# A two-layer decoder on one core: stage ends without GpSimd's drain, another router product, a combine with four places, and expert lists made earlier

## The chip, the cores and the metric

The kernel runs on one core of a Trainium2 chip, as one program in one launch. What counts is the device time of that program in microseconds. The engines are named as the profile names them: PE is TensorE's matmuls (PEld its weight loads), DVE is VectorE, ACT is ScalarE, POOL is GpSimd, SP is SyncE; a q behind a name (POOLq) means the engine's own instruction queue. Each engine has its own instruction stream, and the streams meet only at semaphores.

## The reference

The input is 2048 tokens (16 tiles of 128) of 256 numbers. Layer 0 is two attentions and a mixture of experts, layer 1 again; each ends in a layernorm of the residual sum. The change touches the two mixtures of experts. What they compute, cut from the reference:

```python
# layer 0, run for two turns (z is the residual stream, E = 8 experts, TOP_K = 2)
z_norm = _rmsnorm(z, norm_w)
scores = jax.nn.softmax(z_norm @ router_w, axis=-1)
topk_vals, topk_idx = jax.lax.top_k(scores, TOP_K)
topk_vals = topk_vals / (jnp.sum(topk_vals, axis=-1, keepdims=True) + EPS)
cw = jnp.sum(one_hot(topk_idx, E) * topk_vals[..., None], axis=-2)
for e in range(E):
    mixed = mixed + cw[:, e:e + 1] * _swiglu(z_norm, w1[e], w3[e], w2[e])   # 256 -> 512 -> 256
z = z + mixed
# layer 1, one turn, with biases, inner size 256, and a shared expert (inner size 512) for all tokens
scores = softmax(x @ gate_w.T + gate_b); the two largest scores are the weights
y = sum_e gate_e * expert_e(x);  z = silu(x @ ws1.T + bs1) * (x @ ws3.T + bs3) @ ws2.T + bs2
```

## The kernel before

Only the two chosen experts of a token are computed. The 4096 (token, expert) pairs are sorted by expert into at most 39 tiles of 128 rows (`TILES`). A mixture is two stages, and each stage is a `Block` of the program: when it ends, every engine goes through a drain instruction and then a barrier, and no engine begins the next stage earlier. GpSimd's own drain is among them. The stages follow each other so: attention 0 (Block at L588), layer 0 turn 0 route (`route_tokens`, Block at L1506) and experts (`expert_tiles`, Block at L1755), turn 1 route and experts, attention 1 (Block at L2057), layer 1 route and experts, the last of which stores the output.

**The route stage.** The tokens stand in four blocks of four tiles. In turn 1, SP first loads the expert outputs of turn 0 back in eight loads of 512 KB (L1701), two for each quarter of the tokens, into two places `G`; DVE adds them to `X` with their gates (L1709, L1712), and the loads of the third and fourth quarter wait until a place is used up. PE transposes each block (L1674), ACT and DVE copy the transposes to SBUF, and `logits` (L1339) multiplies: for each tile and each half of the 256 numbers, 128 transposed token columns are the stationary side and the 8 router columns move. The logits of all 16 tiles stand side by side in one PSUM bank, and DVE scales (layer 0, L1629) or biases (layer 1, L1631) them into `LOGIT`, subtracts the largest (L1633, L1634), ACT takes the exponential into `SCORE` (L1587), and DVE picks the two largest (L1351 to L1360). In layer 0, ACT sums squares (L1575), POOL takes the root, ACT scales `X` to `ZN` (L1584, 16 instructions), and SP stores these rows to DRAM (L1540). In turn 0, SP issues the first half of the expert weights (L1526, L1527) ahead of the stores of the rows and the second half behind them. In turn 1, POOL adds the residual, `X`+`X0` (L1566); in turn 0 it copies `X0`.

From the choice, DVE and PE build place numbers and one-hot tiles; PE's 32 index matmuls (L1688) turn these into lists. DVE computes the gates (L1371 to L1379 in layer 0), and then `IDX` (which token row each tile gathers, L1656) and `SIDX` (where the result goes, L1663). In layer 1, PE also runs the shared expert between (`shared_tensor`: first products L1490, second products L1475 and L1479), with the index matmuls behind the last of it, and DVE does the rest of the pair placing in between (`PLACE_STEPS`).

**The expert stage.** For each tile POOL gathers 128 rows by `IDX` (L1771, an indirect DMA), four tiles ahead; PE transposes (L1947), multiplies with the first weights, of which DVE makes a current copy (L1878), in L1960, then the second (L1972); ACT evacuates, and POOL scatters the result by `SIDX` (L1778). So each expert stage has 78 indirect DMAs from POOL. At the end of turn 1 and of layer 1, DVE adds the outputs up in four quarters and normalizes (L1909). In turn 1, SP loads the weights of attention 1 at the start of the stage (L1800 to L1805).

## Time and profile before

| | us |
|---|---|
| runs of the kernel before | 1516.77, 1517.29, 1510.59 (median 1516.77) |
| the profiled execution, its own time | 1512.28 |
| its span in the profile | 1510.3 |
| PE busy | 1260.1 (83%) |
| DVE, ACT, POOL busy | 803.7, 531.1, 480.9 |

The 2.0 us between span and time lie around the program's span. "Granted clock" is the TensorE clock as a share of the full one: 1.00 is 2.4 GHz and 0.50 is 1.2 GHz. A duration in a view by source line is in ns; starts are in us from the span's start. In brackets behind a row of the timeline stands how long the engine sat idle before it and what released it; `<-PEq L1755` means that the engine's own queue was held at line 1755, which is the barrier at a stage's end.

### The profile page before, as it was taken

What the parts mean: (1) busy time and instruction counts of PE and PEld (TensorE: products, weight loads), DVE (VectorE), ACT (ScalarE), POOL (GpSimd) and SP (SyncE); (2) the same over time, 40 slices, a digit from 0 to 9 for tenths busy, and PEclk for the clock granted to TensorE, in tenths of its full rate; (3) what the DMA queues carried; (4) which work ended last, traced back from release to release, by engine and by line L of the source; (5) the groups of instructions that cost most, each with busy time, mean ns of one, the idle gap of its engine ahead of it and who ended that gap; (6) DMA issues with size and microseconds to landing.
All of it is one profiled execution on the core that took longest, in us unless ns stands there. A gap on an engine that the chain in (4) does not pass through costs nothing. (4 is left out here: it accounts for less than half of the span.)

```text
span 1510.3 us, 28016 instructions
## 1 busy us (share of the span) xinstructions
PE 1260.1 (83%) x10269; PEld 1025.9 (68%) x10270; DVE 803.7 (53%) x1691; ACT 531.1 (35%) x1031; POOL 480.9 (32%) x551
## 2 busy tenths in 40 slices
PE   4779989887699999448999990899999889979990
PEld 3545555556599999447999980577777675559980
DVE  5579888853533333362333326467778834214546
ACT  1546777454122222132222220444443312104440
POOL 2354445433333332133333321021232310017751
PEclk9969999995699999658999995899999969989995
DMA  6000000006411111313111103000000051002225
GB/s 213 22 1 2 2 2 2 2 1 250 178 49 49 49 46 38 122 58 119 46 49 49 48 29 115 15 9 15 8 8 8 1 203 69 0 22 84 93 74 167
DMA packets 47110, 87.36 MB, mean 58 GB/s; under 512 B 7386, under 2 KB 30707, under 8 KB 45747
## 3 DMA queue, kind: packets, MB, share of 16 engines
q1 hardware_dynamic: 33746, 50.90, 9.6%
q0 software_dynamic: 11408, 31.74, 6.7%
q10 hardware_dynamic: 1872, 3.57, 0.6%
q8 instruction: 57, 0.93, 0.3%
q14 instruction: 27, 0.21, 0.1%
HBM read 62.47 MB, written 23.72 MB: 57 GB/s over the span
## 5 line engine op out<-in xcount | busy, mean ns | idle before, releaser
L1960 PE MATMUL psum<-ROWS_T,PLACE_G 128*128 128x128 f32 x3120 | 372.6, 277 | 0.0
L1960 PEld LDWEIGHTS psum<-ROWS_T,PLACE_G 128*128 128x128 f32 x3120 | 363.3, 194 | 0.2
L1778 POOL DMA_INDIRECT results<-YS,SIDX x117 | 121.9, 1042 | 287.8 <-ACT YS L1850 276.6
L1888 DVE TENSOR_TENSOR HH<-psum,SLT 128x512 f32<-128x512 f32 x78 | 54.0, 692 | 263.7 <-PE psum L1960 263.7
L1972 PE MATMUL psum<-WB,HH 128*128 x780 | 187.5, 380 | 0.1
L1771 POOL DMA_INDIRECT XS<-rows,IDX x117 | 117.4, 1004 | 201.4 <-POOLq L1506 138.0
L1972 PEld LDWEIGHTS psum<-WB,HH 128*128 128x128 f32 x780 | 139.4, 191 | 14.6 <-issue 0.5
L1878 DVE COPY PLACE_G<-WA 128x2048 f32 (+1 forms) x117 | 122.9, 1052 | 30.2 <-issue 28.9
L1850 ACT ACTIVATE YS<-psum 128x256 f32<-128x256 f32 x117 | 45.0, 385 | 263.4 <-PE psum L1972 263.4
L437 DVE TENSOR_REDUCE MX<-psum 128x4 f32<-128x1024 f32 (+1 forms) x96 | 112.8, 1219 | 30.8 <-PE psum L264 20.2
L1837 ACT ACTIVATE SLT<-psum 128x512 f32<-128x512 f32 x78 | 46.6, 597 | 86.6 <-PE psum L1960 86.6
L304 POOL TENSOR_SCALAR_AFFINE_SELECT PTS<-PTS 128x512 f32<-128x512 f32 x32 | 19.7, 640 | 164.7 <-ACT PTS L423 164.7
L1947 PE MATMUL psum<-IDENT,XS 128*128 128x128 f32 x234 | 46.7, 282 | 27.2 <-DMA XS<-rows,IDX 27.2
L1825 ACT ACTIVATE ROWS_T<-psum,NORMW 128x128 f32<-128x128 f32 x156 | 48.5, 366 | 53.8 <-PE psum L1947 53.7
L1947 PEld LDWEIGHTS psum<-IDENT,XS 128*128 128x128 f32 x234 | 33.1, 145 | 39.7 <-issue 22.9
L1490 PE MATMUL psum<-ZNT,W 128*128 128x512 f32 x128 | 57.7, 610 | 0.0
L712 ACT ACTIVATE PTR<-psum 128x1024 f32<-128x1024 f32 x48 | 46.7, 1028 | 24.0 <-PE psum L1036 18.2
L421 ACT ACTIVATE SHARED<-psum,PADK 128x1024 f32<-128x1024 f32 x48 | 51.0, 1126 | 2.6 <-PE psum L286 1.3
L423 ACT ACTIVATE PTS<-psum 128x1024 f32<-128x1024 f32 x48 | 45.8, 1026 | 17.4 <-PE psum L286 16.6
L1891 DVE SCALAR_TENSOR_TENSOR HH<-psum,BT,SLT 128x128 f32<-128x128 f32 x78 | 23.7, 346 | 43.6 <-PE psum L1960 43.6
L1674 PE MATMUL psum<-IDENT,X 128*128 128x128 f32 x96 | 22.4, 417 | 29.3 <-DVE X L1712 21.0
L389 ACT ACTIVATE LATE<-psum 128x512 f32<-128x512 f32 x48 | 28.6, 598 | 49.7 <-PE psum L380 31.2
(348 smaller groups left out, 2222.9 us busy)
## 6 DMA issues: line engine op xcount, KB each, us to landing
WA<-in_wa SPq DMA_DIRECT2D x8, 1024.0 KB, 9.9
PLACE_G<-results SPq DMA_DIRECT2D x16, 512.0 KB, 4.9
CT<-in_ctxT SPq DMA_DIRECT2D x16, 256.0 KB, 2.7
WB<-in_wb SPq DMA_DIRECT2D x8, 512.0 KB, 11.7
rows<-SHARED SPq DMA_DIRECT2D x8, 512.0 KB, 4.4
G<-results SPq DMA_DIRECT2D x8, 512.0 KB, 4.9
WA<-in_wa SPq DMA_DIRECT2D x8, 512.0 KB, 7.0
X<-in_x SPq DMA_DIRECT2D x8, 256.0 KB, 11.1
```

The source lines that it names most:

```text
L421: last = act.activation(dst, R.pair(name, half), ACT.Exp, bias=g.PADK[:, b, n // KC:n // KC + 1])
L437: R.drained(dve.tensor_reduce(dst, src, AX.X, ALU.max, negate=True), name, half)
L712: R.drained(act.activation(g.PTR[:, n, 2 * half:2 * half + 2, :], R.pair(("T", b, n), half), ACT.Copy), ("T", b, n), half)
L1490: last = pe.matmul(R.bank((which, n, f)), wt[:, at:at + P], g.ZNT[:, c, BT * P * n:BT * P * (n + 1)], start=(c == 0), stop=(c == KC - 1))
L1771: pool.indirect_dma_start(g.XS[:, j % XSLOTS, :], None, g.rows_dram, bass.IndirectOffsetOnAxis(ap=g.IDX[:, j:j + 1], axis=0)).then_inc(g.x ...
L1778: pool.indirect_dma_start(g.y_dram, bass.IndirectOffsetOnAxis(ap=g.SIDX[:, j:j + 1], axis=0), g.YS[:, j % XSLOTS, :], None).then_inc(g.y_s ...
L1825: last = act.activation(g.ROWS_T[:, c % 2, n, :], T[c % 2][:, P * n:P * (n + 1)], ACT.Copy, scale=g.NORMW[:, n:n + 1])
L1878: dve.tensor_copy(g.WCUR[:, c % 2, :, :].rearrange("p c n -> p (c n)"), g.WA[:, bass.ds(e, 1), :, :].rearrange("p a c n -> p (a c n)")).th ...
L1888: dve.tensor_tensor(g.HH[:, c % 2, :, :].rearrange("p f t -> p (f t)"), H3[c % 2][:, 0:FH], g.SLT[:, c % 2, :, :].rearrange("p f t -> p (f ...
L1947: last = pe.transpose(T[c % 2][:, P * n:P * (n + 1)], g.XS[:, slot, P * n:P * (n + 1)], g.IDENT[:])
L1960: last = pe.matmul(bank[:, P * f:P * (f + 1)], g.WCUR[:, c % 2, n, FH * half + P * f:FH * half + P * (f + 1)], g.ROWS_T[:, c % 2, n, :], s ...
L1972: last = pe.matmul(O[c % 2][:, 0:D], g.HH[:, c % 2, f, :], weights(g.WB, e, f, 0, D), start=(f == 0), stop=(f == FC - 1))
```

## The change

- Both stages of the mixtures end without GpSimd's drain. The two attention stages keep theirs.
- Router product: the router's 8 columns, filled up with zeros to 32, are stationary, and 512 tokens move. Each block of tokens has its own 32 columns of the array (`rows_of(b)`), so all four land in one bank. ACT copies this bank to `LGT`, PE transposes it (`token_logits`), and DVE reads the logits from there with a stride.
- In layer 0 the lists are made ahead of the gates. In layer 1 the index matmuls go ahead of the last two groups of the shared expert's second products, and DVE makes the lists ahead of the sums of these.
- The first four gathers are issued by POOL at the end of the route stage, before its barrier, when `IDX` is made and all rows are stored.
- In turn 1's route stage the outputs of turn 0 are loaded into four places, and no load waits for a place.
- Copying and adding `X0` goes to POOL's stream in the expert stage, behind the gathers of tiles 8, 12, 16 and 20. The loads of attention 1's weights wait for 8 tiles of turn 1.

```diff
-        g.RW, g.ROW = ab("RW", [P, KC, E]), ab("ROW", [P, E])
+        g.RW, g.RWN, g.ROW, g.XS = ab("RW", [P, KC, E]), ab("RWN", [P, KC, ROWS]), ab("ROW", [P, E]), ab("XS", [P, XSLOTS, D])
...
     if turn:
-        g.G = ab("G", [P, 2, 2, QT, D])
+        room = ab("ROOM", [P, 4 * QT * D])
+        g.SQUARES = room[:].rearrange("p (t d) -> p t d", t=NT)
+        g.G = room[:].rearrange("p (k n t d) -> p k n t d", k=2, n=2, t=QT)
+        later = g.NORMED.rearrange("p (k n t) d -> p k n t d", k=2, n=2)
+        g.places = [g.G[:, q, :, :, :] for q in range(2)] + [later[:, q, :, :, :] for q in range(2)]
...
-PLACE_STEPS = 8, 2
+PLACE_STEPS = 8, 3
...
-        w = g.RWN if layer == 0 else g.RW
-        for t in range(BT * b, BT * (b + 1)):
-            for c in range(KC):
-                last = pe.matmul(R.bank(("lt",))[:, E * t:E * (t + 1)], g.ZNT[:, c, P * t:P * (t + 1)], w[:, c, :], start=(c == 0), stop=(c == KC - 1))
+            pe.wait_ge(g.rwn_ready, layer + 1)
+            R.wait_free(pe, ("lg",))
+        for c in range(KC):
+            last = pe.matmul(R.bank(("lg",))[rows_of(b), :], g.RWN[:, c, :], g.ZNT[:, c, BT * P * b:BT * P * (b + 1)], start=(c == 0), stop=(c == KC - 1))
         if b == BLOCKS - 1:
-            R.filled(last, ("lt",))
+            R.filled(last, ("lg",))
+
+    def token_logits(pe):
+
+        R.wait_drained(pe, ("lg",))
+        R.wait_free(pe, ("lt",))
+        for t in range(BT):
+            last = pe.transpose(R.bank(("lt",))[:, P * t:P * (t + 1)], g.LGT[:, P * t:P * (t + 1)], g.IDENT[:])
+        R.filled(last, ("lt",))
...
+    def make_lists(dve, step):
+        first, second = (R.bank(("index", n))[:, 0:TILES] for n in range(2))
+        for n in range(2):
+            R.wait_full(dve, ("index", n))
+        step(dve.tensor_copy(g.ROW1[:], first))
+        step(dve.tensor_tensor(g.ROWS1[:], g.ROW1[:], second, ALU.add))
+        dve.tensor_scalar(g.IDX[:], g.ROWS1[:], 1.0, 0.0, ALU.subtract, ALU.max).then_inc(g.idx_ready, 1)
+
+        R.drained(dve.tensor_scalar(g.ROW1[:], first, 0.0, float(NT * P), ALU.is_equal, ALU.mult), ("index", 0))
+        R.drained(dve.scalar_tensor_tensor(g.NONE[:], g.ROWS1[:], 0.0, spare_row, ALU.is_equal, ALU.mult), ("index", 1))
+        for n in range(2):
+            R.wait_drained(dve, ("index", n))
+        step(dve.tensor_tensor(g.ROWS1[:], g.ROWS1[:], g.ROW1[:], ALU.add))
+        step(dve.scalar_tensor_tensor(g.SIDX[:], g.ROWS1[:], 1.0, g.NONE[:], ALU.subtract, ALU.add))
+
+    def lists(pe):
+
+        for n in range(2):
+            R.wait_free(pe, ("index", n))
+            pe.wait_ge(g.onehot_ready, 2 * (k - 1) + n + 1)
+            for t in range(NT):
+                last = pe.matmul(R.bank(("index", n))[:, 0:TILES], g.OS[:, n, :, t], g.OJ[:, n, :, t], start=(t == 0), stop=(t == NT - 1))
+            R.filled(last, ("index", n))
...
+            if n == BLOCKS - 1:
+                for _ in places:
+                    pass
+                make_lists(dve, step)
             if n:
                 add_output(n - 1)
...
+            if n == BLOCKS - 1:
+                lists(pe)
             if n:
                 output(n - 1)
         output(BLOCKS - 1)
 
-    with nc.Block() as block:
+    with nc.Block(no_gpsimd_drain=True) as block:
...
-                token_loads(sp, g, 0)
+                token_loads(sp, g, 0, True)
...
-            if layer == 0 and turn == 0:
-
-                pool.tensor_copy(g.X0[:], X[:]).then_inc(g.residual_ready, 1)
-            elif layer == 0:
-                for b in range(BLOCKS):
-                    tiles = slice(BT * b, BT * (b + 1))
-
-                    pool.wait_ge(g.zn_ready, (k - 1) * BLOCKS + b + 1)
-                    pool.tensor_tensor(X[:, tiles, :], X[:, tiles, :], g.X0[:, tiles, :], ALU.add).then_inc(g.residual_ready, 1)
+            pool.wait_ge(g.idx_ready, k)
+            pool.wait_ge(g.rows_stored, k * BLOCKS * 16)
+            for j in range(XSLOTS):
+                gather_rows(pool, g, j)
...
+            R.wait_full(act, ("lg",))
+            R.drained(act.activation(g.LGT[:], R.bank(("lg",)), ACT.Copy), ("lg",))
...
+            if first_load:
+                step(dve.memset(g.RWN[:], 0.0))
+                dve.wait_ge(g.router_loaded, (4 if layer == 0 else 8) * 16)
+                if layer == 0:
+                    dve.tensor_tensor(g.RWN[:, :, 0:E], g.RW[:], g.NORMW[:].unsqueeze(2).broadcast_to([P, KC, E]), ALU.mult).then_inc(g.rwn_ready, 1)
+                else:
+                    dve.tensor_copy(g.RWN[:, :, 0:E], g.RW[:]).then_inc(g.rwn_ready, 1)
...
+            by_block = [P, BLOCKS, BT, E]
+            scores = R.bank(("lt",)).rearrange("p (t b e) -> p b t e", t=BT, b=BLOCKS)[:, :, :, 0:E]
+            logit = g.LOGIT[:].rearrange("p (b t) e -> p b t e", b=BLOCKS)
             if layer == 0:
                 dve.wait_ge(g.rms_ready, k * BLOCKS)
-                R.drained(dve.tensor_tensor(g.LOGIT[:], scores, spread(g.TRSTD[:]), ALU.mult), ("lt",))
+                R.drained(dve.tensor_tensor(logit, scores, g.TRSTD[:].rearrange("p (b t) -> p b t", b=BLOCKS).unsqueeze(3).broadcast_to(by_block), ALU.mult), ("lt",))
             else:
-                R.drained(dve.tensor_tensor(g.LOGIT[:], scores, g.ROW[:].unsqueeze(1).broadcast_to(each), ALU.add), ("lt",))
+                R.drained(dve.tensor_tensor(logit, scores, g.ROW[:].unsqueeze(1).unsqueeze(1).broadcast_to(by_block), ALU.add), ("lt",))
...
-                shared_vector(dve, places)
+                shared_vector(dve, step, places)
             for _ in places:
                 pass
             if layer == 0:
+                make_lists(dve, step)
                 gates(dve, step)
...
+            token_logits(pe)
...
+def gather_rows(pool, g, j):
+    pool.indirect_dma_start(g.XS[:, j % XSLOTS, :], None, g.rows_dram, bass.IndirectOffsetOnAxis(ap=g.IDX[:, j:j + 1], axis=0)).then_inc(g.xs_loaded[j % XSLOTS], 16)
+
+
+def token_loads(sp, g, r, apart):
 
     sp.wait_ge(g.y_free, XSLOTS + (r + 1) * TILES)
     for q in range(QUARTERS):
-        if q >= 2:
+        if q >= 2 and not apart:
 
             sp.wait_ge(g.g_used, r * QUARTERS + q - 1)
         for n in range(2):
             at = (NT * n + QT * q) * P
-            sp.dma_start(g.G[:, q % 2, n, :, :], g.y_dram[at:at + QT * P, :].rearrange("(t p) d -> p t d", p=P)).then_inc(g.g_loaded[q % 2], 16)
+            sp.dma_start(g.places[q][:, n, :, :], g.y_dram[at:at + QT * P, :].rearrange("(t p) d -> p t d", p=P)).then_inc(g.g_loaded[q], 16)
...
-    dve.wait_ge(g.g_loaded[q % 2], (r * (QUARTERS // 2) + q // 2 + 1) * 32)
+    dve.wait_ge(g.g_loaded[q], (r + 1) * 32)
...
-    with nc.Block() as block:
+    with nc.Block(no_gpsimd_drain=True) as block:
...
+            def residual(q):
+
+                tiles = slice(QT * q, QT * (q + 1))
+                if turn == 0:
+                    pool.tensor_copy(g.X0[:, tiles, :], X[:, tiles, :]).then_inc(g.residual_ready, 1)
+                else:
+                    pool.tensor_tensor(X[:, tiles, :], X[:, tiles, :], g.X0[:, tiles, :], ALU.add).then_inc(g.residual_ready, 1)
+
             def gather(j):
 
-                if j >= XSLOTS:
-
-                    pool.wait_ge(g.t_full, base + j - XSLOTS + 1)
-                pool.indirect_dma_start(g.XS[:, j % XSLOTS, :], None, g.rows_dram, bass.IndirectOffsetOnAxis(ap=g.IDX[:, j:j + 1], axis=0)).then_inc(g.xs_loaded[j % XSLOTS], 16)
+                pool.wait_ge(g.t_full, base + j - XSLOTS + 1)
+                gather_rows(pool, g, j)
+                if layer == 0 and j % 4 == 0 and 8 <= j < 8 + 4 * QUARTERS:
+                    residual(j // 4 - 2)
...
-                if j < TILES:
+                if XSLOTS <= j < TILES:
                     gather(j)
...
+            if layer == 0:
+                pool.wait_ge(g.residual_ready, (turn + 1) * QUARTERS)
...
             if layer == 0 and turn == 1:
+                sp.wait_ge(g.t_full, base + 2 * XSLOTS)
                 for n in "kvqo":
...
-                token_loads(sp, g, r)
+                token_loads(sp, g, r, False)
...
+                    if layer == 0 and q == 0:
+                        dve.wait_ge(g.residual_ready, 2 * QUARTERS)
```

Line numbers differ between the two kernels. POOL at the end of turn 1's route stage, before (L1506 is the stage's end, `barrier_...` its barrier, L1771 a gather, L1778 a scatter):

```order
L1552 TENSOR_TENSOR TRSTD<-SQ,TPOW 128x4 [waits squares_ready] x4
L1566 TENSOR_TENSOR X<-X,X_0 128x1024 [waits zn_ready] x4
L1506 UNCONDITIONAL_BRANCH
L1757 UNCONDITIONAL_BRANCH [waits barrier_Pool_Activation_PE_DVE_SP_gather]
L1771 DMA XS<-rows,IDX 128x256 x4
L1771 DMA XS<-rows,IDX 128x256 [waits t_full] x3
L1778 DMA results<-YS,SIDX 4098x256 [waits y_ready]
```

and now (L1549 is the end, L1725 a gather, L1822 a scatter):

```order
L1595 TENSOR_TENSOR TRSTD<-SQ,TPOW 128x4 [waits squares_ready] x4
L1725 DMA XS<-rows,IDX 128x256 [waits rows_stored,idx_ready]
L1725 DMA XS<-rows,IDX 128x256 x3
L1549 UNCONDITIONAL_BRANCH
L1793 UNCONDITIONAL_BRANCH [waits barrier_Pool_Activation_PE_DVE_SP_gather]
L1725 DMA XS<-rows,IDX 128x256 [waits t_full] x3
L1822 DMA results<-YS,SIDX 4098x256 [waits y_ready]
L1725 DMA XS<-rows,IDX 128x256 [waits t_full]
L1822 DMA results<-YS,SIDX 4098x256 [waits y_ready]
L1725 DMA XS<-rows,IDX 128x256 [waits t_full]
L1808 TENSOR_TENSOR X<-X,X_0 128x1024
L1822 DMA results<-YS,SIDX 4098x256 [waits y_stored0,y_ready]
```

The additions to `X` have left the place ahead of the barrier for later ones between gathers and scatters, and four gathers now stand ahead of it.

PE in turn 0's route stage, before: the products of the last two blocks (L1339), then counting (L1461):

```order
L1339 MATMUL psum<-RWN,SHARED 128x8 [waits bank_drained0,bank_drained5]
L1339 MATMUL psum<-RWN,SHARED 128x8 x7
L1339 MATMUL psum<-RWN,SHARED 128x8 [waits bank_drained2,bank_drained1]
L1339 MATMUL psum<-RWN,SHARED 128x8 x7
L1461 MATMUL psum<-BOTH,TRIB 128x128 [waits bank_drained3,chosen_ready]
```

and now (products L1344, transposes of the logits L1353):

```order
L1344 MATMUL psum<-SHARED,RWN 32x512 [waits bank_drained0,bank_drained5]
L1344 MATMUL psum<-SHARED,RWN 32x512
L1344 MATMUL psum<-SHARED,RWN 32x512 [waits bank_drained2,bank_drained1]
L1344 MATMUL psum<-SHARED,RWN 32x512
L1353 MATMUL psum<-IDENT,LGT 128x128 [waits bank_drained3,bank_drained4]
L1353 MATMUL psum<-IDENT,LGT 128x128 x3
L1502 MATMUL psum<-BOTH,TRIB 128x128 [waits bank_drained4,chosen_ready]
```

Eight moving operands of 8 columns became two of 512 columns, and the transposes wait for ACT's copy.

PE at the end of layer 1's route stage, before (L1475, L1479: second products of the shared expert; L1688: index matmuls):

```order
L1479 MATMUL psum<-B_2,CWT 128x256
L1475 MATMUL psum<-W_2,HT_2 128x256 x4
L1479 MATMUL psum<-B_2,CWT 128x256
L1688 MATMUL psum<-OJ,OS 128x39 [waits onehot_ready,bank_drained0]
L1688 MATMUL psum<-OJ,OS 128x39 x15
L1688 MATMUL psum<-OJ,OS 128x39 [waits onehot_ready,bank_drained1]
L1688 MATMUL psum<-OJ,OS 128x39 x15
```

and now (L1531 first products; L1466 index matmuls; L1516, L1520 second products):

```order
L1531 MATMUL psum<-ZNT,W_2 128x512 [waits bank_drained2]
L1531 MATMUL psum<-ZNT,W_2 128x512
L1466 MATMUL psum<-OJ,OS 128x39 [waits onehot_ready,bank_drained3]
L1466 MATMUL psum<-OJ,OS 128x39 x15
L1466 MATMUL psum<-OJ,OS 128x39 [waits onehot_ready,bank_drained4]
L1466 MATMUL psum<-OJ,OS 128x39 x15
L1516 MATMUL psum<-W_2,HT_2 128x256 [waits bank_drained2,bank_drained5,bank_drained0,bank_drained4]
L1516 MATMUL psum<-W_2,HT_2 128x256 x3
L1520 MATMUL psum<-B_2,CWT 128x256
```

The index matmuls stand 40 second products (L1516 and L1520) earlier, right behind the last first products.

## Rows read from the trace of the kernel before

**Rows 1.** Stretches: us; busy PE, PEld, DVE, ACT, POOL; granted clock, DMA share, GB/s.

```profile
351.00:392.00 41.00, 24.76 (x145) 23.94 (x145) 19.82 (x64) 15.32 (x53) 10.17 (x8) 0.50 0.93 364
397.00:616.00 219.00, 216.75 (x1636) 206.58 (x1635) 72.53 (x77) 60.34 (x155) 74.56 (x76) 0.99 0.15 45
1229.80:1243.20 13.40, 13.40 (x65) 13.40 (x66) 0.00 (x0) 2.39 (x4) 0.00 (x0) 0.50 1.04 372
1243.20:1246.90 3.70, 3.70 (x6) 1.63 (x7) 3.10 (x11) 0.31 (x1) 0.00 (x0) 0.50 1.07 410
```

**Rows 2.** Drains that end the three expert stages, by source line (ns; first, last start).

```profile
L1755 SPq DRAIN  x3: 7/7/122, 391.9 to 1507.6; - x3
L1755 POOLq DRAIN  x3: 6427/7729/7731, 617.7 to 1502.4; - x3
```

**Rows 3.** GpSimd's drain that ends the first attention stage, by source line.

```profile
L588 POOLq DRAIN  x1: 991/991/991, 349.5 to 349.5; - x1
```

**Rows 4.** GpSimd's drain that ends the second attention stage, by source line.

```profile
L2057 POOLq DRAIN  x1: 803/803/803, 1220.6 to 1220.6; - x1
```

**Rows 5.** GpSimd's last work in the first attention stage, timeline (start us, us, engine).

```profile
349.57 0.70 POOL L482 TENSOR_TENSOR ROOTout<-VARout,HALF 128x2 f32<-128x2 f32 x1 [9.10 <-DVE VARout L475]
```

**Rows 6.** Turn 1's experts into the second attention stage, timeline.

```profile
937.47 2.83 DVE L1909 TENSOR_SCALAR X<-X,TMV,TRSTD 128x256 f32<-128x256 f32 x8
945.77 1.09 PE L380 MATMUL psum<-IDENT,X 128*128 128x128 f32 x4 [41.75 <-PEq L1755]
```

**Rows 7.** Turn 0's route stage and first expert tile, timeline.

```profile
365.69 6.47 ACT L1584 ACTIVATE SHARED<-X,TRSTD 128x256 f32<-128x256 f32 x16
365.80 6.83 PE L1339 MATMUL psum<-RWN,SHARED 128*128 128x8 f32 x32
372.59 0.72 SPq L1526 DMA_DIRECT2D WA<-in_wa  x1
...
394.71 2.42 DVE L1878 COPY PLACE_G<-WA 128x2048 f32 x2 [3.38 <-issue]
```

**Rows 8.** Turn 1's route stage and first expert tile, timeline.

```profile
638.46 1.68 DVE L1709 SCALAR_TENSOR_TENSOR X<-G,GATE,X 128x256 f32<-128x256 f32 x4 [1.93 <-DMA G<-results]
...
651.18 9.32 POOL L1566 TENSOR_TENSOR X<-X,X 128x1024 f32<-128x1024 f32 x4 [2.89 <-ACT SHARED L1584]
655.60 0.29 DVE L1629 TENSOR_TENSOR LOGIT<-psum,TRSTD 128x128 f32<-128x128 f32 x1 [8.40 <-PE psum L1339]
655.90 1.28 ACT L1587 ACT_TABLE_LOAD   x1
658.34 2.31 DVE L1351 SCALAR_TENSOR_TENSOR RANK<-LOGIT,CONST 128x128 f32<-128x128 f32 x1
663.48 0.28 DVE L1365 TENSOR_REDUCE TMAX<-SCORE 128x16 f32<-128x128 f32 x1
...
674.09 0.25 DVE L1371 RECIPROCAL TMAX<-TMAX 128x16 f32<-128x16 f32 x1
676.38 0.18 DVE L1656 TENSOR_SCALAR IDX<-ROWS 128x39 int32<-128x39 f32 x1
678.62 1.50 POOL L1771 DMA_INDIRECT XS<-rows,IDX  x1 [18.12 <-POOLq L1506]
687.60 4.67 PE L1960 MATMUL psum<-ROWS_T,PLACE_G 128*128 128x128 f32 x28
```

**Rows 9.** Layer 1: a stretch of 512-column matmuls, and the first tile, timeline.

```profile
1261.63 6.60 PE L1490 MATMUL psum<-ZNT,W 128*128 128x512 f32 x15
...
1343.07 2.74 PE L1688 MATMUL psum<-OJ,OS 128*128 128x39 f16 x32
1349.24 0.92 DVE L1878 COPY PLACE_G<-WA 128x1024 f32 x1
1354.52 3.62 PE L1960 MATMUL psum<-ROWS_T,PLACE_G 128*128 128x128 f32 x16
```

**Rows 10.** GpSimd's scatters in turn 0's experts, by line (busy, mean ns, idle before).

```profile
L1778 POOL DMA_INDIRECT results<-YS,SIDX x37 | 36.7, 993 | 126.2 <-ACT YS L1850 126.2
```

57 lines of the change are left out of this document (19 added, 38 removed).

## The prediction

> **What bounds the kernel now.** I read the table of stretches first [rows 1]: inside the expert stages PE is busy for 216.75 of 219.00 us at nearly the full clock (0.99), so nothing that other engines save there counts. The change works between them, in stretches where PE is mostly idle or runs at the granted clock 0.50. There I read the timeline at each stage end and follow what the first instruction of the next stage waited for.
>
> **The drains.** GpSimd's drain at the end of an expert stage lasts 6.43 to 7.73 us [rows 2]. The 1.3 more of the two longer ones I take for a GpSimd instruction that was still running when they began, so each is 6.43 net, with 78 indirect DMAs issued in its stage. At the end of attention 0 it lasts 0.99 and begins with an addition of 0.70 [rows 3, 5], so net 0.25 to 0.3; GpSimd had issued two DMAs till then. At the end of attention 1 it lasts 0.80, behind the same addition, so about 0.1, with none issued since the drain before it [rows 4]. So the cost follows the DMAs since the last drain, about 6.43 / 78 = 0.082 us each. That is a reading of few points, and it matters below. In the route stages GpSimd's queue ends early, so those drains are priced at nothing.
>
> Removed, by place:
> - Turn 0's experts into turn 1's route: nothing else runs beside the drain, which starts at 617.7 after the last landing. All of it goes: -6.4.
> - Turn 1's experts into attention 1: DVE ends at 937.47 + 2.83 = 940.30 and PE begins at 945.77 [rows 6]. A barrier alone takes some 0.5 (my allowance, from below 1 us): -5.0.
> - The end: SP has seen the stores land at 1507.6 + 0.1, the drain ends at 1502.4 + 7.73 = 1510.1 [rows 2]: -2.4.
> - Attention 1 keeps its drain, and no drain stands between it and the first gather of turn 0. If the cost goes with the DMAs, it now answers for 156: 156 x 0.082 = 12.8, of which the 0.8 shown is mostly the addition; I take **+12.0**. If the cost is a fixed one, or is capped at what 78 cost, it is 6.4 less the 0.8: +5.6. If the queue empties by itself during the 275 us of attention 1, it is 0. I take 12.0, as the rows with 0, 2 and 78 DMAs are nearest to a line, and keep both others for the range.
>
> The Trainium skill ("VectorE: DVE Perf Modes", section "The DRAIN you can't avoid") tells of drains that belong to the program's frame, about 12 ns constant on all five engines. The 6.43 us of [rows 2] contradict that for GpSimd, while SP's 7 ns in the same rows fit it.
>
> **Router product.** A stretch of 15 matmuls of 512 columns took 6.60 us at the full clock, 0.44 each [rows 9]; each block now takes four such instructions (two products, each in two passes), 1.76 at full clock and 3.5 at half. Before, a block took 6.83 / 2 = 3.4 at half [rows 7]. So at the half clock the new product gains nothing. But the clock was 0.50 during 13.40 us of transposes and 8-column products with PE never idle, and rose 3.70 us into the 512-column stream that follows [rows 1]. The new product is such a stream, so I take it that the clock rises within the route stages.
> - *Layer 1.* Rising 3.7 us into the products, near 1233, saves half of the remaining 10.3 us to 1243.2: -5.1, and the 3.70 at half behind it: -1.85. ACT's copy (two times the 0.40 of its 256-column scalings, 6.47 / 16 [rows 7], less some overhead: 0.6) and four transposes cost PE +1.5, and I allow +1.5 more since the shared expert's ring of banks now fills before DVE, whose chain from the logits is no shorter, frees the first. Sum **-3.9**.
> - *Turn 0.* ACT now copies the logits before its scalings, which started at 365.69, beside PE's last products (365.80 + 6.83) [rows 7]. The second half of the weights is issued behind the stores of these rows, at 372.59, and DVE's first copy of a weight at 394.71 waits for it. The queues were at 0.93 of their capacity over the whole stretch [rows 1], so weights, not lists, set the start: all list and gather work gains nothing here. With the clock up, PE's products end near 367.5 and the scalings move by 2 us; of the bytes issued by 372.6 (6.3 MB of weights, 2.1 of rows, 0.2 of tables) the stretch's mean of 364 GB/s has moved 7.9 in 21.6 us, so 0.7 MB or 1.9 us was still queued as cover: **+0.1**. At the half clock the scalings wait until 373.2, stores and weights move by 7.6, less the cover: +5.7.
> - *Turn 1.* DVE's wait of 1.93 for the third quarter goes. The products before 655.50 (the logits row starts at 655.60) get 3.4 shorter, so ACT's copy starts at 655.5 - 1.9 - 3.4 = 650.2, and ACT's chain follows: copy 0.6, scalings 6.47, table 1.28, exponential 0.3: 658.8. DVE's own chain is ahead of that, as GpSimd's addition no longer runs beside it (RANK took 2.31 where the equally large LOGIT took 0.29, and one more was slowed alike). The first user of the exponential, TMAX, moves from 663.48 to 658.8: -4.7 [rows 8].
>
> **Lists and gathers.** In turn 1, the gates go behind the lists (674.09 to 676.38 less two list steps of 0.23: 1.83) and the first gather comes 0.1 behind IDX instead of 678.62 - 676.56 = 2.06 [rows 8]. So it is issued 3.8 earlier, at 674.85; four take 5.0 (1.0 each, as the scatters of [rows 10], plus 0.25), GpSimd reaches the barrier at 679.9, DVE copies the first weight 1.2 later in 1.2 (2.42 for two [rows 7]), and the first product starts near 682.6 to 682.9 instead of 687.60: **-4.75**. In layer 1, the index matmuls (2.74 at 1343.07) only change places with the second products, so PE ends at 1345.8 either way. Then DVE adds the last sum (0.7), barrier, 1.3 to the copy, 0.92 for it [rows 9]: 1349.2 instead of 1354.52 for the first product: **-5.4**; with GpSimd's four gathers long done.
>
> **At nothing.** X0 copies and additions, 2.3 each (9.32 / 4), lie in GpSimd's idle time in a tile, 126.2 / 37 = 3.4 us a tile ahead of a scatter [rows 8, 10]; without that cover 4 x 2.3 = 9 us in each turn at most, if PE ran out of gathers. Attention 1's weights come later but long before 945. The zero fill of the router weights lies under their load.
>
> **Sum.** +0.1 - 6.4 - 4.7 - 4.75 - 5.0 + 12.0 - 3.9 - 5.4 - 2.4 = -20.45. Against the profiled execution's 1512.28: 1491.8, called **1492**. That execution lies 4.5 below the median 1516.77, within the runs shown.
>
> **Rivals.**
> 1. *Cheap last drain.* As forecast, but the drain of attention 1 costs +5.6: 1485.5, or 0: 1480. For it: only three kinds of rows carry the line, and 275 us pass before it. Against it: the two longer drains of [rows 2] begin only when a whole sum over the tokens and its normalizing (from 937.47, [rows 6]) are done, well behind the last scatter, and cost as much as the one that follows at once; waiting did not empty anything.
> 2. *The clock stays at half in the route stages.* Turn 0 +5.7, turn 1 -1.3 - 4.75, layer 1 +2.5 (copy and transposes at half, nothing saved), the rest as above: -5.1, so 1507 with the 12.0, 1501 with 5.6, 1495 with none. For it: each block's product lasts only 3.5 us, with transposes and waits between. It is also the case in which the router edit does not do what it says.
> 3. *All drain terms vanish*, as when removing the drain only uncovers another wait of the same length: -1.8 goes, 1494. By the Trainium skill's constant of the same section this would be the outcome. Against it: nothing but the drain lies between 617.7 and 624.1.
> 4. *Slower: GpSimd's DMA queue without drains.* Between turn 0's first gather and attention 1's end 156 DMAs pass undrained. If an issue past the first 78 had to clear room that the drain cleared before, turn 1's tiles pay. The cover is 3.4 us for two issues, so nothing shows below 1.7 each; the case decides from there. To turn -20 into +8 takes 28 / 39 / 2 = 0.36 more, 2.1 each; with 6.4 for each clearing it is 39 x (12.9 - 3.4) = +370, so some 1510 to 1860. For it: the drain does some work per DMA. Against it: no gather or scatter late in a stage is longer than its fellows in the mean of 0.99 [rows 10].
>
> **How the numbers follow.** Forecast 0.34; rival 1 0.20 at 1485.5 and 0.13 at 1480; rival 2 0.14 at 1507 and 0.11 lower; rival 3 0.03; rival 4 0.05. The range 1478 to 1510 leaves out rival 4 and the tails of the ends. The forecast's own range is 1487 to 1497. 0.5% of the median is 7.6 us, about what a measurement tells from no change, so faster is below 1509.2: all of the forecast, rivals 1 and 3, most of rival 2; 0.80. Same 0.13 (part of rival 2, and repeats of the higher executions), slower 0.07.
>
> **What would show it.** In the changed profile: no GpSimd drain at the ends of the four mixture stages, and one at attention 1's end of about 13 us (about 6.5 or 0.3 in rival 1), with PE waiting for it; the granted clock 1.00 in layer 1's route from about 1233 on the old scale; in turn 0, the second half of the weights issued within 2 us of where it was; in turn 1, the first gather ahead of the barrier and no wait of DVE between the second and third quarter; in layer 1, the first product 3.5 us after PE's last second product. The forecast is wrong if the last drain is short, if PE's clock stays at 0.50 through the logits, or if tiles of turn 1 take longer than those of turn 0.

## The result, and the profile after

| | median us | ratio to before |
|---|---|---|
| before | 1514.66 | |
| changed | 1477.45 | 0.9751 (95% interval 0.9716 to 0.9787) |

The change takes 37 us off the median. In the profiled executions the span goes from 1510.3 to 1477.5, so 32.8 (the profiled execution of the changed kernel, 1479.40, is the slowest of its four, and that of the kernel before lies 2.4 below its median). I divide that into stages by the start of an instruction that marks each end (PE's first transpose of a route stage, its first expert product, GpSimd's last scatter, the first load of the sums, PE's first instruction of attention 1). The forecast's -3.9 and -5.4 for layer 1 stand here by where their parts fall, ahead of the first shared product or behind it.

| from ... to ... | before | after | difference | forecast |
|---|---|---|---|---|
| start, to turn 0's last scatter | 614.45 | 616.62 | +2.17 | +0.1 |
| to turn 1's first load (the drain) | 9.89 | 3.62 | -6.27 | -6.4 |
| to turn 1's first expert product | 63.26 | 50.57 | -12.69 | -9.45 |
| to its last scatter | 217.11 | 218.35 | +1.24 | 0 |
| to attention 1 (with its drain) | 41.05 | 36.68 | -4.37 | -5.0 |
| to layer 1's route (attention 1 and its drain) | 276.64 | 281.39 | +4.75 | +12.0 |
| to its first shared product | 20.80 | 14.14 | -6.66 | -3.6 |
| to its first expert product | 111.32 | 103.53 | -7.79 | -5.7 |
| to its last scatter | 115.18 | 114.39 | -0.79 | 0 |
| to the end (with its drain) | 40.61 | 38.25 | -2.36 | -2.4 |

The forecast of -20.45 had the sign right in every row for which it named a change, and missed the -32.8 by 12.3 us. The largest single miss is attention 1's drain. By source line (durations in ns), this is it; it answers to [rows 4]:

```profile
L2106 POOLq DRAIN  x1: 4897/4897/4897, 1202.0 to 1202.0; - x1
```

GpSimd's drain begins with the same instruction of 0.7 us as before (L482, a root, which the prediction calls an addition) and lasts 4.90 instead of 0.80, so 4.2 net and not 12.8. In the timeline (start, us, engine), DVE's last instruction of attention 1 and PE's first of the route stage:

```profile
1202.81 0.74 DVE L490 TENSOR_SCALAR X<-YP,MEANtwo,ROOTtwo 128x256 f32<-128x256 f32 x2 [0.81 <-POOL ROOTtwo L482]
1207.22 0.44 PE L1709 MATMUL psum<-IDENT,X 128*128 128x128 f32 x1 [7.76 <-PEq L2106]
```

DVE ends at 1203.54, PE begins at 1207.22. That gap of 3.7 was 0.32 before, so the kept drain costs 3.35 on the path. The other 1.4 of that row of the table lie in attention 1 itself, ahead of DVE's end.

Turn 1's route, timeline, answers to [rows 8]:

```profile
645.73 6.47 ACT L1624 ACTIVATE SHARED<-X,TRSTD 128x256 f32<-128x256 f32 x16
653.86 0.29 DVE L1378 TENSOR_REDUCE TMAX<-SCORE 128x16 f32<-128x128 f32 x1 [2.94 <-ACT SCORE L1627]
665.27 0.18 DVE L1451 TENSOR_SCALAR IDX<-ROWS 128x39 int32<-128x39 f32 x1
665.74 1.03 POOL L1725 DMA_INDIRECT XS<-rows,IDX  x1 [22.55 <-DVE IDX L1451]
668.35 0.95 POOL L1725 DMA_INDIRECT XS<-rows,IDX  x1 [0.30 <-issue]
669.43 2.36 DVE L1925 COPY PLACE_G<-WA 128x2048 f32 x2 [1.39 <-PEq L1549]
669.60 2.31 POOL L1725 DMA_INDIRECT XS<-rows,IDX  x1 [0.30 <-issue]
670.80 1.62 PE L2009 MATMUL psum<-ROWS_T,PLACE_G 128*128 128x128 f32 x6 [0.22 <-DVE PLACE_G L1925]
```

The scalings start at 645.73, right behind the copy to LGT, and the first user of the exponential comes 33.6 behind the first load of the stage, against 39.1 before. The first gather is 0.3 behind IDX. Then look at the barrier. DVE's first copy of a weight stands behind it and starts at 669.43, after 1.39 of idle time, so DVE's last work ahead of the barrier, the gates, ended at 668.04. By source line, GpSimd's own queue was at the barrier then:

```profile
L1549 POOLq EVENT_SEMAPHORE  x2: 17/17/17, 668.4 to 668.5; - x2
```

It passed at 668.5, while the third gather was running (668.35 to 669.30) and the fourth had not begun (669.60). The barrier waited for DVE's gates, not for the gathers. From first gather to first product it takes 5.1 us instead of 9.0.

Layer 1's route, stretches with busy PE, PEld, DVE, ACT, POOL, then granted clock, DMA share, GB/s, answer to [rows 1]:

```profile
1207.20:1211.40 4.20, 3.64 (x16) 3.29 (x17) 0.30 (x2) 2.29 (x4) 0.57 (x2) 0.50 0.41 76
1211.40:1213.50 2.10, 2.10 (x4) 0.38 (x4) 0.00 (x0) 0.10 (x1) 2.10 (x2) 0.85 1.00 336
1213.50:1221.30 7.80, 7.11 (x33) 3.10 (x33) 0.00 (x0) 2.77 (x5) 0.01 (x1) 1.00 1.03 408
```

The clock stood at 0.50 up to the first 512-column product at 1211.40, and was at 1.00 from 1213.50 on, before the first block's product ended (1211.40 + 2.19, timeline below). If it rose once, the mean of 0.85 over 2.10 us puts that about 0.6 us into the product. Before, it was 0.50 for 24.5 us from PE's first transpose of this stage; now for some 5. In turn 1's route it rose later: the first block of products ran at 0.50 throughout, by its stretch and by its row of the timeline.

```profile
635.00:638.50 3.50, 3.50 (x5) 0.50 (x4) 3.46 (x11) 2.42 (x10) 1.17 (x1) 0.50 0.00 0
...
634.97 3.62 PE L1344 MATMUL psum<-SHARED,RWN 128*32 128x512 f32 x4
```

These 3.62 us for a block at the half clock compare with 3.4 for the old product [rows 7], so the new product is no faster there; the stretch behind it (638.50 to 646.50) has 0.99. The timeline of layer 1's route answers to [rows 9]:

```profile
1211.40 2.19 PE L1344 MATMUL psum<-ZNT,RWN 128*32 128x512 f32 x4 [0.54 <-DVE RWN L1658]
...
1220.22 0.60 ACT L1619 ACTIVATE LGT<-psum 128x512 f32<-128x512 f32 x1 [2.06 <-PE psum L1344]
1221.36 13.90 PE L1531 MATMUL psum<-ZNT,W 128*128 128x512 f32 x32
...
1321.29 0.69 PE L1520 MATMUL psum<-B,CWT 9*128 9x256 f32 x2
1324.06 0.68 DVE L1925 COPY PLACE_G<-WA 128x1024 f32 x1
1324.89 3.55 PE L2009 MATMUL psum<-ROWS_T,PLACE_G 128*128 128x128 f32 x16 [1.00 <-DVE PLACE_G L1925]
```

The 32 instructions of the first shared products run 13.90 us without a break, 0.43 each. At the end PE's last second product is at 1321.29 + 0.69, DVE's weight copy at 1324.06 and the first expert product at 1324.89, 2.9 behind.

Turn 0, timeline, answers to [rows 7]:

```profile
368.44 6.48 ACT L1624 ACTIVATE SHARED<-X,TRSTD 128x256 f32<-128x256 f32 x16
375.35 0.59 SPq L1569 DMA_DIRECT2D WA<-in_wa  x1
...
397.37 2.37 DVE L1925 COPY PLACE_G<-WA 128x2048 f32 x2 [8.02 <-issue]
```

The scalings began 2.75 later than in [rows 7] (1.9 when the later start of the stage, 0.9, is taken off), and the second half of the weights with them. The first copy of a weight is 2.7 later, the first product (398.75 instead of 397.21) 1.5. And at the start of attention 1, answering to [rows 6]:

```profile
922.45 2.83 DVE L1956 TENSOR_SCALAR X<-X,TMV,TRSTD 128x256 f32<-128x256 f32 x8
925.83 1.08 PE L380 MATMUL psum<-IDENT,X 128*128 128x128 f32 x4 [37.37 <-PEq L1791]
```

DVE ends at 925.28, PE begins 0.55 later instead of 5.5.

### The profile page after: what moved, and what is told of

The parts are those of the page before. It is cut to its first block and busy times, and to the rows that moved or that the text cites. A ratio compares the mean times of both kernels' runs of the same rounds, so it can differ in the third digit from the quotient of the medians.

```text
span 1477.5 us, 27790 instructions
## 1 busy us (share of the span) xinstructions
PE 1240.8 (84%) x10137; PEld 988.3 (67%) x10138; DVE 801.8 (54%) x1694; ACT 531.9 (36%) x1034; POOL 482.5 (33%) x554
## 5 line engine op out<-in xcount | busy, mean ns | idle before, releaser
L1822 POOL DMA_INDIRECT results<-YS,SIDX x117 | 122.3, 1046 | 273.4 <-ACT YS L1897 261.8
L1725 POOL DMA_INDIRECT XS<-rows,IDX x117 | 117.7, 1006 | 194.4 <-DVE IDX L1451 129.2
L1884 ACT ACTIVATE SLT<-psum 128x512 f32<-128x512 f32 x78 | 46.6, 597 | 89.3 <-PE psum L2009 89.3
L1531 PE MATMUL psum<-ZNT,W 128*128 128x512 f32 x128 | 55.8, 594 | 0.0
L421 ACT ACTIVATE SHARED<-psum,PADK 128x1024 f32<-128x1024 f32 x48 | 50.9, 1123 | 2.9 <-PE psum L286 1.6
L1531 PEld LDWEIGHTS psum<-ZNT,W 128*128 128x128 f32 x128 | 24.0, 190 | 29.4 <-issue 29.4
```

The source lines that it names most:

```text
L421: last = act.activation(dst, R.pair(name, half), ACT.Exp, bias=g.PADK[:, b, n // KC:n // KC + 1])
L1531: last = pe.matmul(R.bank((which, n, f)), wt[:, at:at + P], g.ZNT[:, c, BT * P * n:BT * P * (n + 1)], start=(c == 0), stop=(c == KC - 1))
L1725: pool.indirect_dma_start(g.XS[:, j % XSLOTS, :], None, g.rows_dram, bass.IndirectOffsetOnAxis(ap=g.IDX[:, j:j + 1], axis=0)).then_inc(g.x ...
L1822: pool.indirect_dma_start(g.y_dram, bass.IndirectOffsetOnAxis(ap=g.SIDX[:, j:j + 1], axis=0), g.YS[:, j % XSLOTS, :], None).then_inc(g.y_s ...
```

## The experiments

Where the text below gives the time of a stage, it is an interval of the table above. Differences are against the changed kernel unless another is named.

**Drains: is the kept one needed, and what sets its length?** Four kernels. The first takes the last drains away:

```diff
-    with nc.Block() as block:            # both attention stages
+    with nc.Block(no_gpsimd_drain=True) as block:
```

> The changed kernel with the drain of GpSimd taken from the two attention stages as well. Theory A (the kept drain of attention 1, 4.9 us long, is all that its stage end costs; nothing else needs it): PE starts layer 1's route about 0.3 us behind DVE's last instruction instead of 3.7, so -3.4 us against the changed kernel, some 1474 us. Theory B (the drain does work on the DMA queue that has to be done anyway): the first indirect DMAs of layer 1 or the end of the program take some 4 us longer and the time stays at 1477.

```profile
1196.31 0.73 DVE L490 TENSOR_SCALAR X<-YP,MEANtwo,ROOTtwo 128x256 f32<-128x256 f32 x2 [0.81 <-POOL ROOTtwo L482]
1197.43 1.08 PE L1709 MATMUL psum<-IDENT,X 128*128 128x128 f32 x4 [4.48 <-PEq L2106]
```

Timeline of DVE's last and PE's first instruction at that place: 0.39 between them. The stage of attention 1 goes from 281.39 to 277.88, so -3.5, and nothing returns elsewhere (the first gathers, tiles and end are as they were). The median is 1473.65, ratio to before 0.974 (0.9708 to 0.9772): theory A by the trace, while the intervals of the two ratios overlap.

The second puts a drain back behind turn 1's experts, the third behind turn 0's:

```diff
# expert_tiles of the changed kernel, e2 and e3
-    with nc.Block(no_gpsimd_drain=True) as block:
+    with nc.Block(no_gpsimd_drain=not (layer == 0 and turn == 1)) as block:
...
+    with nc.Block(no_gpsimd_drain=not (layer == 0 and turn == 0)) as block:
```

> The changed kernel with GpSimd's drain back at the end of turn 1's experts, where it answers for 156 indirect DMAs and follows 50 us after the last. Theory A (cost by the count of DMAs since the last drain, 0.082 us each, as predicted): that drain lasts about 12.8 us net of the instruction before it, the one of attention 1 falls to 0.1, and the time is 8 us above the changed kernel. Theory B (a drain clears at most what 78 DMAs left, or costs the same after any large count): 6.4 us, and the time is 2 us above the changed kernel. Theory C (the cost falls with the time since the last DMA): below 6.4 us.

```profile
L1791 POOLq DRAIN  x1: 5443/5443/5443, 918.5 to 918.5; - x1
```

It answers for 156 DMAs, runs behind an instruction of 1.2 us, and lasts 4.2 net: the same as 275 us later in the changed kernel. Neither A nor B foresaw that 156 DMAs cost less than 78; C would fit this row alone, and falls with the next run. (This kernel and the next were run once each, 1474.43 and 1484.40, and so were the three that count below, at 1474.65, 1471.29 and 1472.36; what is read from them is rows.)

> The changed kernel with GpSimd's drain back at the end of turn 0's experts; attention 1's drain then answers for 78 indirect DMAs instead of 156, after the same 300 us. The drain at turn 0's end lasts 6.4 us in all theories, and the first load of turn 1 comes 6.3 us later. Theory A (by count): attention 1's drain, net 4.1 us in the changed kernel, halves to about 2.1. Theory B (cap) and theory C (time since the last DMA): it stays at about 4.1.

```profile
L2106 POOLq DRAIN  x1: 7175/7175/7175, 1204.4 to 1204.4; - x1
```

With 78 DMAs on record, attention 1's drain lasts 7.18, 6.45 net. It did not halve, it grew. So 78 cost 6.43 at once and 6.45 after some 300 us, and 156 cost 4.17 some 34 us after the last of them (the expectation had 50) and 4.17 after 275 us more. The length goes with a count, but not in proportion.

The fourth is the kernel before with one edit, which shows the share of the drains alone:

```diff
# expert_tiles of the kernel before
-    with nc.Block() as block:
+    with nc.Block(no_gpsimd_drain=True) as block:
```

> The kernel before with one word changed: the expert stages end without GpSimd's drain; route and attention stages keep it. The drains of the route stages then answer for the 78 indirect DMAs of the expert stage before, but GpSimd reaches them some 15 us (turn 1) ahead of DVE, so they stay hidden. Saved as predicted: 6.3 at turn 0's end, 4.9 at turn 1's, 2.4 at the program's end; attention 1's drain answers for 78. Theory A (by count, as seen in the changed kernel 4.1 for 156): it lasts 2.1 net, the sum is -11.7. Theory B or C: 4.1 net, the sum is -9.9. So the drains alone make about a third of the -37 us measured.

```profile
L2057 POOLq DRAIN  x1: 7179/7179/7179, 1213.8 to 1213.8; - x1
```

The same 7.18 for 78 DMAs (turn 1's; turn 0's were cleared by the route stage's drain, hidden). The median is 1505.72 against 1514.8 before, ratio 0.9941 (0.992 to 0.9963): -9, of 37. Stage by stage against the kernel before: -6.45 at turn 0's end, -5.2 at turn 1's, -2.4 at the end, and +5.4 on the way through attention 1, so -8.6. (The profiled execution itself, with a span of 1507.6, was 5.8 longer in its other stages, which the edit does not touch.) With the 6.4 net of the row above in place of 2.1 or 4.1, the sum that was expected becomes -7.6; all three lie in the interval, so the row decides, not the time.

**The count.** The kernel without drains, with single drains in GpSimd's stream behind the n-th DMA:

```diff
+DRAIN_AT = [10, 30, 70, 170]      # e11: [60, 190], e12: [110, 230]
+def counted(pool, g):
+    g.issued = getattr(g, "issued", 0) + 1
+    if g.issued in DRAIN_AT:
+        pool.drain()
...
# called behind each gather and each scatter
```

> The changed kernel without drains at stage ends, but with single drains of GpSimd in its stream where 10, 30, 70 and 170 DMAs have been issued in the mixtures, so after 12 (two more in attention 0), 20, 40 and 100 since the drain before; nothing else hangs on them. Seen so far: 0.08 us after 0 DMAs, 0.2 after 2, 6.4 after 78, 4.2 after 156. Theory A (0.08 us for each DMA still on record, and the record is cleared when about 105 have gathered): 1.0, 1.7, 3.3 and 8.2 us. Theory B (a saturating cost that falls again beyond some count): the first three as in A, the fourth between 5 and 6.4. Theory C (a cost by size class or time, not count): the first three not in proportion.

> As the run before, with drains after 62 and 130 DMAs. Theory A: 5.1 and (130 - 105 = 25) 2.1 us. Theory B: 5.1 and about 5.

> As the run before, with drains after 112 and 120 DMAs. Theory A: 0.6 and 1.3 us. Theory B: 5.5 to 6 and 5.5.

Each of these drains stands right behind a scatter. In GpSimd's timeline it shows as idle time between that scatter's end and the next DMA, of which 0.70 (0.81 at 120) lies between the drain's end and that DMA. The DMA behind each drain, for 40 and 100 DMAs, then 62 and 130, then 112 and 120:

```profile
583.21 1.51 POOL L1735 DMA_INDIRECT XS<-rows,IDX  x1 [4.03 <-issue]
1342.14 0.97 POOL L1735 DMA_INDIRECT XS<-rows,IDX  x1 [8.94 <-issue]
...
559.82 0.97 POOL L1735 DMA_INDIRECT XS<-rows,IDX  x1 [5.84 <-issue]
1365.72 0.97 POOL L1735 DMA_INDIRECT XS<-rows,IDX  x1 [3.17 <-issue]
...
758.54 0.96 POOL L1735 DMA_INDIRECT XS<-rows,IDX  x1 [9.93 <-PE psum L2008]
1426.63 0.97 POOL L1833 DMA_INDIRECT results<-YS,SIDX  x1 [2.87 <-issue]
```

These idle times less 0.70 (0.81) give the table, as do 3.04 and 3.00 for 12 and 20 (the values at 0, 2 and 78 come from [rows 2 to 5], 156 from above):

| DMAs since the last drain | 0 | 2 | 12 | 20 | 40 | 62 | 78 | 100 | 112 | 120 | 130 | 156 |
|---|---|---|---|---|---|---|---|---|---|---|---|---|
| net us | 0.1 | 0.25 | 2.3 | 2.3 | 3.3 | 5.1 | 6.4 | 8.2 | 9.2 | 2.1 | 2.5 | 4.2 |

From 40 to 112 it is 0.082 us for each DMA. At 12 and 20 the drain costs more than that line. I read the 2.1 to 2.5 at 12, 20, 120 and 130 as what a drain right behind a scatter costs at least; no run tests this by itself, and without it the first three values of theory A are missed. Between 112 and 120 about 105 DMAs fall off the record: 4.2 / 0.082 = 51 are left of 156, and at most 30 of 130. So theory A's slope and its size of the step are right, and its place (105) is too early (9.2 was measured at 112, where it had 0.6); B is out, and so is C from 40 on.

No drain stands where they fall off, and the traces show the place. In the changed kernel the 114th indirect DMA since the last drain, a scatter of turn 1 behind an addition to `X`, started after 2.33 of idle time, where the scatters behind the three other additions of that stage have 0.86 to 0.87. It is not that scatter: ten of the fourteen kernels have 114 or more indirect DMAs since a drain or the start, and in all ten such a pause stands ahead of the 114th, wherever it falls. The other four (the kernel before, the one with turn 0's drain, the kernel before without drains behind its experts, and the first of the counting kernels) never have more than 100, and show no such pause. The kernels without any drain have a second one, ahead of the 220th, 106 after the first. By row: the changed kernel; the 174th in all of the second counting kernel, 114 behind its drain; the 224th of the third, 114 behind its drain; and the 220th of the kernel without drains.

```profile
762.14 1.00 POOL L1822 DMA_INDIRECT results<-YS,SIDX  x1 [2.33 <-issue]
...
1339.77 0.99 POOL L1833 DMA_INDIRECT results<-YS,SIDX  x1 [2.08 <-issue]
...
1412.64 0.99 POOL L1833 DMA_INDIRECT results<-YS,SIDX  x1 [1.74 <-issue]
...
1403.94 0.99 POOL L1822 DMA_INDIRECT results<-YS,SIDX  x1 [1.87 <-issue]
```

The scatters next to the last three have 0.30 to 0.61, so a pause is 1.1 to 1.8 us. Place, count and length agree: with 106 gone, 50 are left of 156, and the drain showed 51. What GpSimd does in the pause no trace shows.

**The router product.** The old product in the changed kernel:

```diff
-        for c in range(KC):
-            last = pe.matmul(R.bank(("lg",))[rows_of(b), :], g.RWN[:, c, :], g.ZNT[:, c, BT * P * b:BT * P * (b + 1)], ...)
+        for t in range(BT * b, BT * (b + 1)):
+            for c in range(KC):
+                last = pe.matmul(R.bank(("lt",))[:, E * t:E * (t + 1)], g.ZNT[:, c, P * t:P * (t + 1)], g.RWN[:, c, 0:E], ...)
...
-            token_logits(pe)
```

> The changed kernel with the router product of before (tokens stationary, 8 columns moving; no copy to LGT, no transposes of logits); all else as changed. Theory A (the 512-column product is what raises the granted clock within the route stages): the clock is 0.50 through the routes as before; layer 1's first shared product starts 20.8 us after the stage's start instead of 14.1 and runs its first 3.7 us at half speed, +8.5 in all; turn 1 +1 (there ACT's scalings set the time), turn 0 -0.6 (the scalings no longer wait for the copy); sum about +9, 1486 us. Theory B (the clock rises because the stages have less idle time ahead of the products, whatever the product): the clock is 1.00 from the second block on and the time is within 2 us of the changed kernel.

```profile
618.00:660.00 42.00, 21.81 (x113) 21.23 (x113) 23.29 (x68) 19.00 (x58) 4.39 (x4) 0.50 0.44 151
1215.00:1226.00 11.00, 11.00 (x53) 11.00 (x54) 0.00 (x0) 1.19 (x2) 0.00 (x0) 0.50 1.04 389
1226.00:1230.00 4.00, 4.00 (x6) 1.59 (x7) 3.59 (x13) 0.72 (x2) 0.00 (x0) 0.53 1.05 406
```

Stretches of turn 1's route and of layer 1's: 0.50 all through, with PE busy 11.00 of 11.00 us in the second. Only 1226.00 to 1230.00, the beginning of the 512-column stream, begins to rise (0.53). The first shared product comes 20.93 after the stage's start (14.14), and the stage behind it takes 2.1 more; turn 1's route takes 52.9 instead of 50.6, more than the 1 that was expected. The median is 1486.79 (ratio 0.981, 0.9773 to 0.9847), +9.3. The intervals of the two kernels overlap a little; the clock and the 11.2 us in these stages decide: theory A. It also shows that the old product on a busy PE does not raise the clock in 11.00 us, while with the new one it rose in layer 1 within the first block and in turn 1 at its end. The other kernels bear this out, with one exception to its simplest form. In the nine route stages with the old product (three kernels) the clock stays at 0.50 to the last product; in the thirty with the new one it always reaches 1.00, mostly 0.4 to 4.1 us after the first product began. But in four of the thirty it stood at 1.00 before that, behind the sixteen transposes; so in layer 1 of the first counting kernel, whose first product starts at 1201.80:

```profile
1201.50:1201.80 0.30, 0.00 (x0) 0.03 (x1) 0.05 (x1) 0.12 (x1) 0.30 (x2) 1.00 0.64 150
```

So transposes alone can raise it too, and why they do in some executions is open.

**Gathers ahead of the barrier.**

```diff
-            pool.wait_ge(g.idx_ready, k)          # end of the route stage
-            pool.wait_ge(g.rows_stored, k * BLOCKS * 16)
-            for j in range(XSLOTS):
-                gather_rows(pool, g, j)
...
-                if XSLOTS <= j < TILES:            # expert stage
+                if j < TILES:
                     gather(j)
```

> The changed kernel with the first four gathers issued behind the barrier again (lists still ahead of the gates). Theory A (GpSimd's queue passes the barrier while its gathers still run, so issuing them ahead costs the barrier nothing): turn 1's first gather moves from 0.3 behind the index list to 0.7 behind the barrier, 3 us later, and the first product with it, +2.5; layer 1's first gather moves behind the barrier too, and the first product waits 3.5 to 4 us for it; turn 0 waits for weights, 0; sum +6 to +6.5, 1484 us. Theory B (as predicted, four gathers ahead hold the barrier up by what they take): turn 1 loses only 0.9, layer 1 the 4; +5.

```profile
665.19 1.51 POOL L1721 DMA_INDIRECT XS<-rows,IDX  x1 [25.75 <-POOLq L1549]
665.35 2.37 DVE L1922 COPY PLACE_G<-WA 128x2048 f32 x2 [1.39 <-PEq L1549]
670.88 2.34 PE L2006 MATMUL psum<-ROWS_T,PLACE_G 128*128 128x128 f32 x10
...
1321.80 1.10 POOL L1721 DMA_INDIRECT XS<-rows,IDX  x1 [110.14 <-POOLq L1549]
1327.91 2.34 PE L2006 MATMUL psum<-ROWS_T,PLACE_G 128*128 128x128 f32 x10
```

DVE's copy comes 1.39 behind DVE's own last work, the barrier in between, exactly as in the changed kernel, so there the four gathers ahead of the barrier hold nothing up. Turn 1's route grows by 2.7 (A had 2.5, B 0.9) and layer 1 up to the first expert product by 5.0 (both had about 4), which sum to 7.7; turn 0's route is 2.7 shorter, some 0.8 below what that stage takes where nothing in it differs (44.6 to 46.5). The median is 1482.58 (0.9793, 0.9761 to 0.9824), +5.1. By DVE's 1.39 and turn 1's stage theory A; the median alone does not divide A from B.

**Four places.** `token_loads(sp, g, 0, False)` instead of `True`:

> The changed kernel in which turn 1's loads of the third and fourth quarter wait for a place again. Theory A (as predicted, the wait was on the path): DVE waits about 1.9 us for the third quarter, everything behind moves by that, +1.9. Theory B (loads issued all at once slow the first quarter's own landing and give part of it back; DVE's first wait was 5.5 us before and is 5.6 now): +1 or less.

```profile
634.30 1.67 DVE L1745 SCALAR_TENSOR_TENSOR X<-SHARED,GATE,X 128x256 f32<-128x256 f32 x4 [1.74 <-DMA SHARED<-results]
```

The wait of DVE for the third quarter is there again, 1.74, and 0.27 for the fourth, while the wait of 0.48 for the second that the changed kernel has is gone; the stage is 1.1 longer (51.7 instead of 50.6). That pair alone would speak for theory B. But the stage varies: in the seven kernels that leave turn 1's route as changed it takes 49.1 to 50.9, and their wait for the second quarter goes from 0 to 0.96. The two at 49.1 have no such wait, and against them the stage here is 2.5 longer, A's 1.9 or more. So the waits are on the path, loads issued all at once give part of it back in some executions, and what the edit is worth lies between 0.8 and 2.5; the median, 1477.8 (0.9762, 0.9729 to 0.9794), can't be told from the changed kernel's.

**A further version.** DVE instead of ACT copies the logits' bank:

```diff
-            R.wait_full(act, ("lg",))
-            R.drained(act.activation(g.LGT[:], R.bank(("lg",)), ACT.Copy), ("lg",))
...
+            R.wait_full(dve, ("lg",))
+            R.drained(dve.tensor_copy(g.LGT[:], R.bank(("lg",))), ("lg",))
             R.wait_full(dve, ("lt",))
```

> The changed kernel with the copy of the logits bank to LGT done by DVE instead of ACT. Theory A (ACT's chain of copy, 16 scalings, table load and exponential sets the choice of experts in turn 1, and the scalings set the issue of the second half of the weights in turn 0): scalings begin 2.5 us earlier in turn 1, and the first user of the exponential moves by 2.4; in turn 0 scalings begin 1.5 earlier and the second half of the weights with them; -3.5 to -4 in all, 1473.5 us. Theory B (DVE's chain from the logits is as long, or the weights' end is set by the DMA rate): less than -1.

```profile
639.98 6.48 ACT L1622 ACTIVATE SHARED<-X,TRSTD 128x256 f32<-128x256 f32 x16
648.11 0.28 DVE L1378 TENSOR_REDUCE TMAX<-SCORE 128x16 f32<-128x128 f32 x1 [0.27 <-ACT SCORE L1625]
```

In turn 1 the scalings start at 639.98, 22.6 behind the first load (25.5 before this edit), and the stage is 2.9 shorter (47.7; the kernels that leave it as changed take 49.1 to 50.9). In turn 0 the second half of the weights is issued 3.8 earlier in the stage, but the first product comes only 0.9 earlier, which is within what that stage varies. That the DMA rate sets the time there, as [rows 1] had it, fits, and was not tested. So A in turn 1, and in turn 0 B by its size; the median is 1472.61 (0.9729, 0.9701 to 0.9758).

> The changed kernel with DVE's copy of the logits and without any drain of GpSimd. If the two effects add (3.4 for the drain of attention 1, 3.5 to 4 for the copy): -7 to -7.5 against the changed kernel, 1470 us; if one takes the other's place, between 1473 and 1474.

1470.28, ratio 0.9705 (0.9678 to 0.9733). It has the lowest median here, 3.0% below the kernel before and 7 us below the changed one. The intervals of these two overlap a little, and 1473 to 1474 lies in this kernel's own interval too; that the two effects add is shown by the stages (turn 1's route 46.6 instead of 50.6, attention 1 277.8 instead of 281.4).

## Why the prediction was wrong

- **The failed step: "so the cost follows the DMAs since the last drain ... it now answers for 156: 156 x 0.082 = 12.8".** The slope was right (0.082 from 40 to 112), and would have held a little beyond 78; the extension to 156 was not right: ahead of the 114th indirect DMA 105 or 106 fall off the record, so that the drain showed 51 and not 156 (4.2 us net). The kept drain cost 3.35 instead of 12.0, 8.65 of the 12.3 us missed. The prediction had called the reading one of few points and priced a cap (+5.6) and nothing (0) as rivals; the measured value lies between the two, and with the forecast for the rest the time would have been 1483.
- **Layer 1 up to the first product: -14.45 instead of -9.3.** Two terms were mis-sized. The clock was expected to rise 3.7 us into the products, near 1233 on the old scale, and rose within the first block's 2.19 us; the six us of products and transposes between then ran at full clock as well, which is worth 3. One rise was too little to read a delay from: in turn 1 it took the first block's whole 3.62, and over the ten kernels with the new product 1.0 to 4.1 us in turn 1, but in layer 1 at most 1.4. Why layer 1 is earlier is open. And the 1.5 allowed for a stall of the shared products' banks did not come: the 32 instructions run without a break.
- **Turn 1's route: -12.7 instead of -9.45.** The chain up to the exponential went as worked out (-5.5, forecast -4.7), and so did lists and first gather (-3.3, forecast -3.8). The step "GpSimd reaches the barrier at 679.9", behind its four gathers, failed: GpSimd's queue passed the barrier at 668.5 with the fourth gather yet to begin, and the barrier waited for DVE's gates alone. That is worth 3. (No run puts GpSimd's drain back at this place; that the drain would have held the barrier is argued.)
- **Right:** the drains at turn 0's, turn 1's and the program's end (-6.27, -4.9 by DVE's end to PE's start, -2.36), and that turn 0 gains nothing (that its weights set the start fits the run with DVE's copy, and was not tested by itself). The rise of the clock by the new product, the condition of the forecast against rival 2, holds and its worth is shown by the old product (+9.3). Rival 3 did not come either: each dropped drain gave back what of it lay behind the other engines' work, so the constant that this rival leans on does not describe them.
- **Small losses that I had at nothing:** turn 0 +1.3 behind a start that is 0.9 later, turn 1's tiles +1.2, attention 1 itself +1.4. In the other runs turn 1's tiles vary from 217.2 to 218.5, and turn 0's route from 44.6 to 46.5 in those that leave it as changed (45.9 and 47.2 in the two that leave it as before), so the first two are within that. Attention 1, up to DVE's end, takes 275.8 to 277.7 in kernels that do not differ there (276.3 before); why is open.
- **The wait for a place** was on the path, but its 1.93 is not what the edit gives: with all loads issued at once DVE waits up to 0.96 for the second quarter (0.48 in the changed kernel). Between 0.8 and 2.5 is left, 1.1 in the profiled pair.
- The rival on the slower side did not come: turn 1's tiles keep the pace of the others with 156 DMAs undrained, and with 236 in the kernel without any drain. The pause ahead of the 114th is one in about 105 DMAs, not one for each.

## What to carry to other kernels

A wait whose length goes with the work since it was last done is cheap to move, but not cheap to extrapolate: measure it at counts beyond those in the trace before pricing a longer interval. A dropped drain may give more than its own length: without it, work still in an engine's queue did not hold the barrier here, so first loads can be issued there. And price a product by what it does to the granted clock behind it, too: the same sums as a 512-column stream were worth some 9 us in stages where the new form is no faster at the half clock (3.62 against 3.4 a block).
